# A gated expert layer computed by sorted tiles instead of densely, in a fused nine-part transformer kernel on one Trainium2 core

## The chip, the cores and the metric

One Trainium2 chip, one NeuronCore of it. A core has five engines that run side by side and wait for each other only through semaphores: PE (TensorE, matrix products into PSUM), DVE (VectorE), ACT (ScalarE), POOL (GpSimd) and SP (SyncE, which here only issues DMAs). Sixteen DMA engines move data between DRAM and SBUF. The metric is the device time of one execution in microseconds (us), as the median of several runs.

## The reference, cut to what matters

The input `x` is 64 sequences of 64 tokens of 128 values: 4096 tokens, or 32 tiles of 128 tokens. Four layers follow, each a cross attention and a feed-forward, both added to `x` through a tanh gate. The change touches the feed-forwards of layers 0 and 1 and, through the transport of `x`, the attentions of layers 1 and 2.

```python
# layer 0 feed-forward; h = layernorm(x) enters as x (its own attention comes first and is not changed)
h = _rmsnorm(x, ln2_w).reshape(-1, 128)
rprobs = softmax(h @ gate_w.T)                       # 8 experts
topw, topi = top_k(rprobs, 2);  topw = topw / topw.sum(-1)
for e in range(8):                                   # every token, weight 0 where not chosen
    g = silu(h @ w1[e].T) * (h @ w3[e].T)            # 256 wide
    out += (g @ w2[e].T) * wfull[:, e:e + 1]
return x + out
# layer 1 feed-forward ("switch"): one expert a token
route = argmax(softmax(t @ switch_w + switch_b))
h = gelu(t @ w1[e] + b1[e]);  y = h @ w2[e] + b2[e]  # 512 wide
out = y * route_prob_max
```

## The kernel before

`x` stays in SBUF as `X`, 32 tiles of 128 tokens by 128 values in float32. The program is a list of nine parts, each written separately for every engine: attention `x0`, attention `f0`, `Experts` (layer 0's gated experts), attention `x1`, `Switch`, `WholeAttention` (layer 2's), `Choices`, attention `x3`, `Mixture`. At the end of a part each engine drains and counts `part_done`; no engine begins the next part before all four compute engines have ended this one (`enter`). SP issues DMAs in program order too, and `load_late` puts transfers for later parts behind those of part 0 and part 3. Most parts go through the 32 tiles in 8 groups of 4.

**Experts** is dense. For each group of 512 tokens and each of the 8 experts it computes the 512 hidden columns of all tokens. A product of these is three products of rounded parts (`product`, L118 to L120: high by high, low by high, high by low), 4 times for an expert; then ACT's silu (L1090), DVE's multiplication (L1142), 8 products back (L1051, each a float32 product that the profile counts as two matmuls) and DVE's addition with the token's weight into `X` (L1120). The choice of the two experts (class `Route`) runs between these.

**Switch** sorts. DVE chooses an expert for each token, ranks are counted with PE, and POOL writes the 32 tiles' normalised rows to DRAM with 32 indirect DMAs, each row to its place among its expert's rows (L1503). SP reads them back in order, in four transfers (L1519). Then 39 tiles of 128 rows follow, each of one expert: PE turns the tile (L1272), multiplies it up, 128x512 (L1277), DVE adds the bias (L1455), ACT applies gelu (L1348), PE turns the 512 hidden columns back (L1284), ACT copies them (L1353), PE multiplies down (L1292), DVE adds the second bias (L1461). The expert's number comes from SBUF into a register (`value_load`, L1452 on DVE). The results go to DRAM in four transfers, 32 indirect DMAs on POOL fetch them token by token (L1508), and DVE adds them to `X`, scaled by the share.

**Attention** begins with the statistics of a group of `X` (DVE, `layer_stats`, L589 to L594), POOL's inverse root (L601), DVE's normalisation (L418), and PE's transposes, while SP loads the context (L580). **WholeAttention** does the same on 8 groups, as a loop with registers on PE, ACT, DVE and POOL. **Mixture**, not changed but for names of semaphores, already sends sorted results from its tiles straight to the output with indirect DMAs (L2254).

Of the kernel before, what the change touches and what calls it, by code (L numbers as in the profile page):

```python
# [23 lines left out]
P = 128  # L24
# [117 lines left out]
class Attention:  # L142
# [10 lines left out]
    def __init__(self, k, kind):  # L153
# [11 lines left out]
            | {n: 0 if self.rope else 8 * GROUPS for n in ("ctx0", "ctx1")})  # L165
# [238 lines left out]
    def vector(self, dve):  # L404
# [3 lines left out]
        def stats(n):  # L408
            layer_stats(dve, k, n, s["stats"])
# [134 lines left out]
    def gpsimd(self, pool):  # L544
# [13 lines left out]

        def prologue():
            layer_rstd(pool, k, 0, s, past, self.rope)  # L560
            block_keys(0, 0, range(HB // 2))
            layer_rstd(pool, k, 1, s, past, self.rope)

        def body(g, gp, first, last):
            if not last:
                block_keys(g + 1, 1 - gp, range(HB))
                layer_rstd(pool, k, g + 2, s, past, self.rope)
# [67 lines left out]
class WholeAttention:  # L635
# [6 lines left out]
    def __init__(self, k):  # L642
# [5 lines left out]
                                                                                  "values1")})  # L648

    def tensor(self, pe):  # L650
# [27 lines left out]
        def back(g, gp):  # L678
            pe.wait_ge(s["exp"], past["exp"] + g + 1)
            at_least(pe, s["PT"], g, past["PT"])  # L680
            pe_gate(pe, k)
# [4 lines left out]
        def multiply(g, gp):  # L686
# [3 lines left out]
            pe_gate(pe, k)  # L690
# [19 lines left out]
        run_groups(pe, prologue, body, lambda: None)  # L710

    def scalar(self, act):
# [30 lines left out]
        run_groups(act, prologue, body, lambda: None)  # L743

    def vector(self, dve):
        k, s, past = self.k, self.s, self.past

        def normalise(n):
            layer_stats(dve, k, n, s["stats"])
# [46 lines left out]
        run_groups(dve, prologue, body, lambda: None)  # L796

    def gpsimd(self, pool):
        k, s, past = self.k, self.s, self.past
        layer_rstd(pool, k, 0, s, past)  # L800
        with pool.Fori(1, GROUPS + 1) as g:
            layer_rstd(pool, k, g, s, past)

    def sync(self, sp):
# [7 lines left out]

        for g in range(GROUPS):
            load(g, g % 2)


class Route:
# [4 lines left out]
    def __init__(self, k, kind):  # L822
        self.k, self.kind = k, kind
        own = ("w", "wTp", "wT", "bias", "biased") if kind == "f1" else ()
        self.s, self.past = k.signals(
            {n: GROUPS for n in ("stats", "rstd", "xn", "lnT", "hT", "logits", "lg", "e", "exp") + own})
        self.E = {"f0": E0, "f1": E1, "f3": E3}[kind]
        self.weights = k.route if kind == "f3" else k.route8
        self.gate = ATT_W(k.att_w, {"f0": "gate0", "f1": "switch", "f3": "gate3"}[kind])

        self.turned = k.bank[7] if kind == "f3" else k.bank[6]
        self.logits_at = k.bank[7][:, 0:TPG * self.E]


    def turn(self, pe, n):
        k, s, past = self.k, self.s, self.past
        pe.wait_ge(s["xn"], past["xn"] + n + 1)
        at_least(pe, s["hT"], n, past["hT"])
        if self.kind == "f3":
            at_least(pe, s["lg"], n, past["lg"])  # L840
        for c in range(TPG):
            last = pe.transpose(self.turned[:, c * P:(c + 1) * P], k.xn[:, c, :], CONST(k.const, "ident"))
        last.then_inc(s["lnT"], 1)

    def logits(self, pe, n):
        k, s, past = self.k, self.s, self.past
        pe.wait_ge(s["hT"], past["hT"] + n + 1)
        at_least(pe, s["lg"], n, past["lg"])
        if self.kind == "f1":
            at_least(pe, s["biased"], n, past["biased"])  # L850
        for c in range(TPG):
            last = pe.matmul(self.logits_at[:, c * self.E:(c + 1) * self.E], k.hT[0][:, c * P:(c + 1) * P],
                             self.gate, start=True, stop=True)
        last.then_inc(s["logits"], 1)

    def keep(self, act, n):

        k, s, past = self.k, self.s, self.past
        act.wait_ge(s["lnT"], past["lnT"] + n + 1)
        at_least(act, s["logits"], n, past["logits"])  # L860
        scale = ATT_W(k.att_w, "ln2") if self.kind == "f0" else 1.0
        fn = ACT.Identity if self.kind == "f0" else ACT.Copy
        act.activation(k.hT[0][:, :], self.turned[:, :], fn, scale=scale).then_inc(s["hT"], 1)

    def exps(self, act, n):
        k, s, past = self.k, self.s, self.past
        act.wait_ge(s["e"], past["e"] + n + 1)
        width = {"f0": 2, "f1": E1, "f3": E3}[self.kind]
        act.activation(k.ex[:, :, 0:width], k.ex[:, :, 0:width], ACT.Exp).then_inc(s["exp"], 1)

    def statistics(self, dve, n):
        k, s = self.k, self.s
        dve.drain()
        if self.kind != "f0":
            layer_stats(dve, k, n, s["stats"])
            return

        for c in range(TPG):
            dve.bn_stats(k.bn[:, c, :], k.XH[:, bass.ds(n * TPG + c, 1), :].rearrange("p a n -> p (a n)"))
        dve.drain()  # L880
        for c in range(TPG):
            dve.bn_aggr(k.mv[:, c, :], k.bn[:, c, :])
        dve.drain()
        dve.tensor_tensor(k.veps[:, :], k.mv[:, :, 0], k.mv[:, :, 0], ALU.mult)
        dve.drain()
        dve.tensor_tensor(k.veps[:, :], k.veps[:, :], k.mv[:, :, 1], ALU.add)
        dve.drain()
# [109 lines left out]
def run_routed(eng, body, tail):  # L997
# [6 lines left out]
    tail()  # L1004


class Experts:

# [1678 lines left out]
```

## Time and profile before

| | us |
|---|---|
| median of 3 runs (lowest, highest) | 2009.37 (2008.95, 2011.67) |
| the profiled execution, its own time | 2008.28 |
| span of its records | 2006.4 |
| busy: PE, DVE, ACT, POOL | 1604.9, 1279.7, 743.6, 497.8 |
| mean granted TensorE clock, as a share of 2.4 GHz | 0.895 |

The profile gives for each instruction its start and duration, for each idle stretch what ended it, and the chain of work that ended last. The parts follow each other strictly, so the time is the sum of their stretches, and a change in one part counts in full if it moves the end of that part.

### The profile page before, as it was taken

The numbers are of one execution on the slowest core, as the hardware profiler recorded it, in microseconds if no ns is written. First come the engines' busy times: TensorE is split into PE (matmuls) and PEld (weight loads), VectorE is DVE, ScalarE is ACT, GpSimd is POOL, SyncE is SP. The second block draws the span as 40 slices with busy tenths as digits, with TensorE's granted clock in tenths as the row PEclk, the third lists the DMA queues.
The fourth block names the chain that finished last, engine by engine and source line by source line (L and its number), as shares of the span: only waits on it lengthen the run. The fifth ranks groups of instructions, "written<-read, shape, count | busy, mean of one in ns | idle before, by whom it ended". The sixth has DMA issues, their size and how long they took to land.

```text
span 2006.4 us, 39807 instructions
## 1 busy us (share of the span) xinstructions
PE 1604.9 (80%) x13746; PEld 1190.4 (59%) x13746; DVE 1279.7 (64%) x3472; ACT 743.6 (37%) x1317; POOL 497.8 (25%) x609
## 2 busy tenths in 40 slices
PE   5999588877999998899519626898899501999998
PEld 3666255556888886566517513455466501888887
DVE  4776477767776675787504337686778683566654
ACT  2555133442333332566115313233566101444443
POOL 3232133320000000332250141565342215111111
PEclk9999699998999998999659858799999655999999
DMA  2042000000000000022120122000000003000000
GB/s 103 12 118 94 0 1 2 1 2 1 1 0 0 0 0 11 17 77 108 67 88 27 38 57 57 1 1 11 18 17 2 10 10 118 7 10 8 9 10 8
DMA packets 36968, 56.29 MB, mean 28 GB/s; under 512 B 3382, under 2 KB 28345, under 8 KB 35648
## 3 DMA queue, kind: packets, MB, share of 16 engines
q1 hardware_dynamic: 32032, 44.79, 6.8%
q0 software_dynamic: 4768, 9.25, 1.4%
q8 instruction: 106, 1.74, 0.4%
q14 instruction: 62, 0.51, 0.1%
HBM read 38.36 MB, written 15.99 MB: 27 GB/s over the span
## 4 chain that ended last, share of the span: by engine, by line
PE 55%; DVE 16%; issue 10%; POOL 6%; DVEq 6%; ACT 3%; DMA 2%; POOLq 1%; ACTq 0%; SPq 0%
PE psum L1051 5%; PE psum L221 4%; PE psum L1896 3%; PE psum L209 3%; PE psum L197 3%; PE psum L118 3%; PE psum L120 2%; PE psum L119 2%; PE psum L1853 2%; PE psum L1852 2%; PE psum L1854 2%; PE psum L191 2%; PE psum L248 2%; DVE psum L433 2%; DVEq L432 2%
## 5 line engine op out<-in xcount | busy, mean ns | idle before, releaser
L601 POOL TENSOR_TENSOR rstd<-veps,minus_half 128x4 f32<-128x4 f32 x62 | 62.7, 1011 | 601.5 <-DVE veps L594 298.9
L431 DVE TENSOR_REDUCE top<-psum 128x16 f32<-128x1024 f32 x128 | 156.1, 1219 | 53.1 <-PE psum L197 52.7
L364 ACT ACTIVATE work<-psum 128x1024 f32<-128x1024 f32 x128 | 131.4, 1026 | 151.9 <-DVE psum L433 151.3
L555 POOL TENSOR_SCALAR work<-work,const,zero 128x512 f32<-128x512 f32 x240 | 186.5, 797 | 0.0
L357 ACT ACTIVATE work<-psum 128x512 f32<-128x512 f32 x256 | 138.8, 595 | 115.8 <-PE psum L209 115.5
L433 DVE TENSOR_TENSOR psum<-psum,top 128x1024 f32<-128x1024 f32 x128 | 157.8, 1233 | 9.9 <-issue 0.4
L221 PEld LDWEIGHTS psum<-Vblk,work 128*64 128x64 f32 x4096 | 130.2, 138 | 42.0 <-issue 22.8
L197 PE MATMUL psum<-work 64*64 64x512 f32 x1024 | 147.9, 651 | 6.1 <-issue 3.3
L209 PEld LDWEIGHTS psum<-const,work 128*128 128x128 f32 x1024 | 116.2, 143 | 60.4 <-issue 48.9
L221 PE MATMUL psum<-Vblk,work 128*64 128x64 f32 x4096 | 146.4, 224 | 5.7 <-DVE work L445 5.6
L1090 ACT ACTIVATE work<-psum 128x512 f32<-128x512 f32 x128 | 75.8, 599 | 194.9 <-PE psum L120 194.8
L209 PE MATMUL psum<-const,work 128*128 128x128 f32 x1024 | 139.1, 280 | 0.0
L1051 PEld LDWEIGHTS psum<-arena_a,work 128*128 128x128 f32 x1024 | 124.0, 192 | 5.9
L1051 PE MATMUL psum<-arena_a,work 128*128 128x128 f32 x1024 | 124.4, 275 | 0.0
L118 PE MATMUL psum<-HThigh,f_high 128*128 (+1 forms) x256 | 109.5, 428 | 17.4 <-DVE work L1142 17.4
L1142 DVE TENSOR_TENSOR work<-psum,work 128x512 f32<-128x512 f32 x128 | 85.6, 688 | 52.3 <-ACT work L1090 47.1
L2254 POOL DMA_INDIRECT out_dram<-work,arena_b x37 | 36.3, 982 | 273.9 <-DVE work L2206 264.8
L120 PE MATMUL psum<-HThigh,w_low 128*128 (+1 forms) x256 | 102.9, 402 | 0.0
L119 PE MATMUL psum<-HTlow,f_high 128*128 (+1 forms) x256 | 102.8, 402 | 0.0
L1852 PE MATMUL psum<-f_high,hx_high 128*128 (+1 forms) x259 | 99.5, 384 | 1.1 <-DVEq L112 1.1
L1853 PE MATMUL psum<-f_low,hx_high 128*128 (+1 forms) x259 | 90.6, 350 | 0.0
L1854 PE MATMUL psum<-f_high,hx_low 128*128 (+1 forms) x259 | 90.5, 349 | 0.0
(381 smaller groups left out, 3394.2 us busy)
## 6 DMA issues: line engine op xcount, KB each, us to landing
work<-ctx_t_dram SPq DMA_DIRECT2D x32, 256.0 KB, 3.1
arena_b<-f_w_dram SPq DMA_DIRECT2D x2, 2048.0 KB, 11.9
arena_a<-f_w_dram SPq DMA_DIRECT2D x2, 1984.0 KB, 20.6
arena_a<-f_w_dram SPq DMA_DIRECT2D x2, 1536.0 KB, 11.7
mixed_dram<-blank SPq DMA_DIRECT2D x3, 900.0 KB, 10.2
arena_b<-mixed_dram SPq DMA_DIRECT2D x3, 900.0 KB, 7.5
work<-f_b_dram SPq DMA_DIRECT2D x1, 2560.0 KB, 10.8
X<-x_dram SPq DMA_DIRECT2D x1, 2048.0 KB, 12.5
```

The source lines that it names most:

```text
L118: pe.matmul(out, weights[0], x[0], start=True, stop=False)
L119: pe.matmul(out, weights[0], x[1], start=False, stop=False)
L120: return pe.matmul(out, weights[1], x[0], start=False, stop=True)
L197: last = pe.matmul(k.bank[2 * (c % 2) + n][b * S:(b + 1) * S, :], k.QT[gp][rows, at:at + S], k.Kblk[gp][rows, 2 * c + b, :, :], start=not ...
L209: last = pe.transpose(k.bank[4 + half][:, p * P:(p + 1) * P], k.probs[c % 2][:, at:at + P], ident)
L221: last = pe.matmul(k.bank[6][b * S:(b + 1) * S, p * S:(p + 1) * S], k.PT[c % 2][:, p * P + b * S:p * P + (b + 1) * S], k.Vblk[gp][:, at:at ...
L357: act.activation(k.PT[c % 2][:, half * GT:(half + 1) * GT], k.bank[4 + half][:, :], ACT.Copy).then_inc(s["PT"], 1)
L431: dve.tensor_reduce(top, sc, AX_X, ALU.max)
L433: dve.tensor_tensor(sc, sc, top.unsqueeze(2).broadcast_to([P, H, S]), ALU.subtract).then_inc(s["shifted"], 1)
L555: last = pool.tensor_scalar(k.Kblk[gp][:, :, h, :], src, CONST(k.const, "head")[:, h:h + 1], k.zero[:, 0:1], ALU.mult, ALU.add)
L1051: last = pe.matmul(k.bank[4 + e % 2][:, c * P:(c + 1) * P], k.hid[e % 2][:, f, c * P:(c + 1) * P], self.down_w[:, e, f, :], start=(f == 0) ...
L1852: pe.matmul(out, x[0], k.w3_parts[0][:, bass.ds(at, cols)], start=True, stop=False)
```

## The change

1. `Experts` is replaced by `Gated`, in float32 without rounded parts. The 8 experts have fixed regions in DRAM of 4096 rows each. The 32 tiles go through the choice in 4 batches of 8 (`BATCH`). ACT normalises the rows; DVE finds the two best experts of each token, its weights, and with PE's running counts its place in both regions; each row is 128 values, 8 weights and 8 row numbers. POOL sends each tile twice, so 64 indirect DMAs (`scatter`). Then `PAIR_TILES` = 71 tiles of one expert each are fetched one by one by SP, with the address from a register, into a ring of 8. For a tile PE makes a transpose, 4 products up and 2 down; the hidden columns come out transposed, because the expert's up weights, which DVE copies to a fixed place (`fetch`), are the stationary operand. DVE scales the result by the weight, and POOL scatters it to one of two arrays in DRAM, by whether the expert is the token's first or second.
2. The next attention, `x1`, gets the two arrays added to `X`: POOL issues 16 DMAs with addition (`bring`), 2 for each group, the second of a group after the first has landed; the group's statistics wait for both.
3. `Switch` also carries each token's raw `x`, inverse deviation, shift, share and number in its row (132 values instead of 128). ACT normalises after the sort. The up weights are the stationary operand, so the transposes of the hidden columns and ACT's copies of them go; the first bias moves into 4 gelu instructions. The result is the whole new `x` of the token, and POOL scatters it tile by tile from the loop; the store, the 32 gathers and the final additions go.
4. `WholeAttention` is unrolled and loads `X` from DRAM group by group (SP). Two small matmuls a group (`pe_gate`) go.
5. Part 0's late transfers gain 17 fills of the regions with zeros: 32896 rows of 576 bytes.

```diff
-        self.program = [Attention(self, "x0"), Attention(self, "f0"), Experts(self, "f0"), Attention(self, "x1"),
+        self.program = [Attention(self, "x0"), Attention(self, "f0"), Gated(self), Attention(self, "x1"),
...
+            for n in range(lo, hi):                                   # Gated, POOL: scatter(b, lo, hi)
+                at = b * 2 * self.BATCH + n
+                pool.indirect_dma_start(k.region_dram, bass.IndirectOffsetOnAxis(slot[:, at:at + 1], 0),
+                                        self.rows(b)[:, n // 2, :], None).then_inc(s[f"g_sent{b % self.RING}"], 16)
...
+        for j in range(PAIR_TILES):                                   # Gated, SP
+            first = sp.value_load(self.at("first_row").bitcast(I32)[0:1, j:j + 1], min_val=0, max_val=E0 * REGION)
+            at_least(sp, s["Y"], j - self.READ + 1, past["Y"])
+            sp.dma_start(self.at("in")[:, at:at + GATED_ROW], k.region_dram[bass.ds(first, P), :]).then_inc(s[f"in{i}"], 16)
...
+        def fetch(j):                                                 # Gated, DVE
+            e = dve.value_load(self.owner(j), min_val=0, max_val=E0 - 1)
+            at_least(dve, s["up"], j - 1, past["up"])
+            dve.tensor_copy(self.at(f"up{j % 2}"), k.arena_a[:, bass.ds(e * 2 * F0, 2 * F0)]).then_inc(s["fetched"], 1)
+        def hidden(j):
+            dve.wait_ge(s["silu"], past["silu"] + j + 1)
+            dve.tensor_tensor(self.at(f"hid{j % 2}"), k.bank[2 + j % 2][:, F0:2 * F0], self.at(f"silu{j % 2}"), ALU.mult)\
+                .then_inc(s["hid"], 1)
+        def result(j, e):
+            dve.wait_ge(s["y"], past["y"] + j + 1)
+            dve.scalar_tensor_tensor(out=self.at("row_id").bitcast(I32)[:, i:i + 1], in0=self.at("empty")[:, j:j + 1],
+                                     scalar=float(1 << 20), in1=self.sorted(j, "id")[:, bass.ds(e, 1)], ...)
+            dve.tensor_scalar(self.at(f"out{i}"), k.bank[6 + j % 2][:, 0:P], self.sorted(j, "w")[:, bass.ds(e, 1)], None,
+                              ALU.mult)
+            dve.drain().then_inc(s["Y"], 1)
...
+        def bring(i, g):                                              # Attention x1, POOL
+            if i == 1:
+                pool.wait_ge(s[f"half{g}"], past[f"half{g}"] + 16)
+            pool.dma_start(k.X[:, at, :], k.parts_dram[i, :, at, :], accum_op=ALU.add).then_inc(...)
...
-        for t in range(TILES):                                        # Switch, POOL
-            pool.indirect_dma_start(self.rows(t), None, k.results_dram, bass.IndirectOffsetOnAxis(slot[:, t:t + 1], 0))\
-                .then_inc(s[f"back{t // 8}"], 16)
+        for j in range(SLOT_TILES):
+            i = j % self.RING
+            pool.wait_ge(s["Y"], past["Y"] + j + 1)
+            pool.indirect_dma_start(k.x_rows, bass.IndirectOffsetOnAxis(self.sorted(j, "id").bitcast(I32), 0),
+                                    self.at(f"result{i}"), None, bounds_check=B * S - 1, oob_is_err=False)\
+                .then_inc(s[f"back{i}"], 16)
```

## Rows read from the trace of the kernel before

**Rows 1.** The page: the chain of work that ended last, shares of the span.

```profile
PE 55%; DVE 16%; issue 10%; POOL 6%; DVEq 6%; ACT 3%; DMA 2%; POOLq 1%; ACTq 0%; SPq 0%
```

**Rows 2.** Stretches: length, busy PE, PEld, DVE, ACT, POOL, clock, DMA share, GB/s.

```profile
448.00:789.00 341.00, 316.21 (x1888) 276.44 (x1888) 240.54 (x850) 102.23 (x159) 8.20 (x8) 0.97 0.00 0
789.00:959.00 170.00, 148.07 (x1952) 96.91 (x1952) 125.55 (x265) 96.22 (x145) 56.57 (x77) 0.94 0.16 63
...
1043.00:1138.00 95.00, 92.99 (x585) 70.08 (x585) 38.37 (x78) 51.87 (x118) 0.00 (x0) 0.98 0.14 41
```

**Rows 3.** Timeline, starts of Mixture and Experts: start, duration, engine, line, operation.

```profile
1569.62 0.87 DVE L1986 BATCH_NORM_STATS2 bn<-X 128x6 f32<-128x128 f32 x4 [3.48 <-DMA work<-sort_dram]
...
1571.40 1.01 POOL L2241 TENSOR_TENSOR work<-work,minus_half 128x4 f32<-128x4 f32 x1 [30.25 <-DVE work L1994]
...
449.32 0.38 DVE L882 BATCH_NORM_AGGREGATE mv<-bn 128x2 f32<-128x6 f32 x4
...
1695.00 0.88 ACT L1941 ACTIVATE work<-arena_b 128x128 f32<-128x128 f32 x2 [72.16 <-DMA arena_b<-mixed_dram]
...
454.34 0.69 ACT L863 ACTIVATE hT<-psum,att_w 128x512 f32<-128x512 f32 x1 [8.39 <-PE psum L842]
...
455.08 1.87 PE L852 MATMUL psum<-att_w,hT 128*128 128x8 f32 x8 [0.84 <-ACT hT L863]
```

**Rows 4.** Timeline, POOL's indirect DMAs in Mixture, the first shown beside DVE's copies.

```profile
1652.59 1.17 POOL L2249 DMA_INDIRECT mixed_dram<-arena_b,work  x1 [0.30 <-issue]
...
1687.59 0.96 POOL L2249 DMA_INDIRECT mixed_dram<-arena_b,work  x1 [0.30 <-issue]
...
1689.93 6.21 SPq L2266 DMA_DIRECT2D arena_b<-mixed_dram  x4
```

**Rows 5.** Timeline, one of Switch's 39 tiles on PE.

```profile
1085.63 0.14 PEld L1272 LDWEIGHTS psum<-const,work 128*128 128x128 f32 x1
...
1087.15 1.06 PE L1292 MATMUL psum<-arena_b,work 128*128 x8
...
1087.93 0.14 PEld L1272 LDWEIGHTS psum<-const,work 128*128 128x128 f32 x1
```

**Rows 6.** Sources L1452, L1461, L111: durations in ns, least, median, most; first, last start.

```profile
L1452 DVEq TENSOR_LOAD <-work x39: 300/302/556, 997.8 to 1132.1; - x39
L1452 DVEq FUSED_REGOPS  x39: 190/190/207, 998.4 to 1132.4; - x39
...
L1461 DVEq FUSED_REGOPS  x39: 69/69/69, 1051.4 to 1137.0; - x39
L1461 DVE TENSOR_TENSOR work<-psum,work x39: 290/292/292, 1051.6 to 1137.1; 128x128 f32<-128x128 f32 x39
...
L111 DVE CAST HThigh<-work x8: 426/427/428, 456.3 to 730.6; 128x512 f32 x6, 128x512 fp32r<-128x512 f32 x2
```

**Rows 7.** Groups by line: DVE on 128x256 out of PSUM in WholeAttention.

```profile
L762 DVE TENSOR_TENSOR work<-psum,att_w 128x256 f32<-128x256 f32 x8 | 3.3, 418 | 2.2 <-PE psum L674 2.2
```

**Rows 8.** Timeline, from Switch's last tile to WholeAttention's first instruction.

```profile
1137.46 0.36 SPq L1523 DMA_DIRECT2D results_dram<-work  x1
...
1141.34 0.99 POOL L1508 DMA_INDIRECT work<-results_dram,work  x1 [103.60 <-DMA results_dram<-work]
...
1180.13 0.94 POOL L1508 DMA_INDIRECT work<-results_dram,work  x1 [0.30 <-issue]
...
1186.41 0.87 DVE L589 BATCH_NORM_STATS2 bn<-X 128x6 f32<-128x128 f32 x4 [1.55 <-POOLq L2316]
```

**Rows 9.** Timeline, the start of attention x1.

```profile
788.95 0.87 DVE L589 BATCH_NORM_STATS2 bn<-X 128x6 f32<-128x128 f32 x4
...
795.06 1.09 PE L238 MATMUL psum<-const,xn 128*128 128x128 f32 x4 [0.93 <-ACT work L342]
```

**Rows 10.** Timeline of SP's queue: the fills of mixed_dram in part 0.

```profile
138.15 10.40 SPq L2598 DMA_DIRECT2D mixed_dram<-blank  x4
```

**Rows 11.** Source L580: landing of the context's transfers of 256 KB.

```profile
DMA to landing us min/median/max: 2.6/2.9/12.7
```

More of the change, by code:

```diff
@@ L967, in choose0 @@
+            dve.tensor_tensor(each, self.marks(b), share.unsqueeze(3).broadcast_to([P, self.BATCH, 2, E0]), ALU.mult)
             dve.drain()
-            dve.tensor_tensor(self.weights[:, bass.ds(n * TPG, TPG), 0:E], k.pk[:, 0, :, 0:E], k.pk[:, 1, :, 0:E], ALU.add)
-        else:
-            x, xh = (v[:, bass.ds(n * TPG, TPG), :] for v in (k.X, k.XH))
-            dve.scalar_tensor_tensor(out=x, in0=xh, scalar=k.gates[:, 4:5], in1=x, op0=ALU.mult, op1=ALU.add)
-    def choose(self, dve, n, step):
-        self.choose0(dve, n, step)
@@ new lines, in residual @@
+        def residual(g):
+            at = slice(g * TPG, (g + 1) * TPG)
+            dve.scalar_tensor_tensor(out=k.X[:, at, :], in0=k.XH[:, at, :], scalar=k.gates[:, 4:5], in1=k.X[:, at, :],
+                                     op0=ALU.mult, op1=ALU.add)
+        dve.wait_ge(s["g_tables"], past["g_tables"] + 16)
+        dve.tensor_scalar(self.earlier(0), self.table("region"), 1.0 / P, None, ALU.mult)
+        statistics(0)
+        statistics(1)
+        for b in range(self.nb):
+            choose(b)
+            if b + 2 < self.nb:
+                statistics(b + 2)
+            weigh(b)
+            place(b)
@@ L990, in gpsimd @@
+        owners()
+        for g in range(GROUPS):
+            residual(g)
+        dve.wait_ge(k.loaded["f0"], 16 * k.loads["f0"])
+        owner = {}
+        for j in range(PAIR_TILES + 2):
+            if j < PAIR_TILES:
+                owner[j] = fetch(j)
+            if 1 <= j <= PAIR_TILES:
+                hidden(j - 1)
+            if j >= 2:
+                result(j - 2, owner[j - 2])
     def gpsimd(self, pool):
         k, s, past = self.k, self.s, self.past
-        layer_rstd(pool, k, 0, s, past)
@@ new lines, in gated_constants @@
+def gated_constants():
+    c = np.zeros((P, GATED_W.width), np.float32)
+    row = np.arange(P)
+    GATED_W(c, "before")[:] = row[:, None] < row[None]
+    GATED_W(c, "ones")[:] = 1.0
+    GATED_W(c, "first")[:] = E0 - np.arange(E0)[None]
+    GATED_W(c, "region")[:] = REGION * np.arange(E0)[None]
+    GATED_W(c, "start")[:] = np.arange(PAIR_TILES)[None] * P
+    GATED_W(c, "number")[:] = np.arange(E0)[None]
+    GATED_W(c, "line")[:] = np.arange(PAIR_TILES)[None] * P + row[:, None]
+    GATED_W(c, "token")[:] = row[:, None] * TILES + np.arange(TILES)[None]
+    return c
```

876 lines of the change are left out of this document (474 added, 402 removed).

## The prediction, made before the changed kernel was run

> **What bounds the kernel now.** Read the page's chain first: PE holds 55% of it, and 10% is "issue" [rows 1]. The parts are strictly one after the other, so the next view is that of the stretches. `Experts` takes 341.0 us and PE is busy in 316 of them at a granted clock of 0.97, the 2.4 GHz level: it is plainly PE's work [rows 2]. Switch's loop of 39 tiles takes 95 us with PE busy for 93 [rows 2], a tile each 2.30 us (from 1085.63 to 1087.93) [rows 5]. Around that loop only POOL moves: between the last tile's result (1137.46) and the next part (1186.41) lie 48.95 us, in which 32 gathers follow each other at 1.25 us, (1180.13 - 1141.34) / 31 [rows 8]. So the change replaces a stretch bound by PE with one that must be built from other rows, and cuts one bound by POOL.
>
> **The new gated part, step by step.** The stretch before the first scatter has nothing to cover it. SP's tables are waited for, 3.5 us as in Mixture [rows 3]. Statistics of 8 tiles, two times 0.87 and 0.38 with gaps and two short steps: 3.3. POOL's root 1.1. ACT's 8 normalisations from SBUF with a scale, two in 0.88: 3.5. Eight transposes at the lower clock, 1.09 for four [rows 9]: 2.1. Two copies of 0.69: 1.4. Eight small products, 1.87 for four [rows 3]: 3.7. The choice is 13 short DVE steps; one lies between a quarter of the four aggregates' 0.38 [rows 3] and the 0.29 of 128 columns [rows 6]; with its drain I take 0.25, so 3.3. PE's nine rank products and DVE's statistics of batch 2 and weights run beside each other, about 4.8; the places 0.8; POOL's start 0.8. Sum 28.3.
>
> POOL then sends 64 tiles. One indirect DMA takes 0.96 and 0.30 to the next [rows 4], so 64 × 1.26 = 81, and two roots between them 2.3. DVE needs about 9 us for a batch and POOL 20, so the later batches, and the 8 additions of the residual into `X`, hide under POOL. The last scatter lands 2.3 after its start (1687.59 to 1689.93) [rows 4], 1.1 more than its pitch. Together 84.4. SP reads a register (0.5), issues, and waits for the data, 2.9 as for the context [rows 11]: 3.8.
>
> Now the 71 tiles, on each engine:
> - PE: 4 float32 products of 128x128 took 1.06 [rows 5]; six are 1.6, the transpose 0.14: 1.8 us.
> - DVE, in order and with a drain ahead of the register load: load 0.30 and its register steps 0.19 and 0.02, then one step of 0.07 for each address that hangs on the register, three [rows 6]; the copy of 512 columns 0.43 [rows 6]; the multiplication on 256 columns 0.42 [rows 7]; the row number 0.17, between the same two rows; the scaling 0.28, near L1461's 0.29 [rows 6]; four gaps and the drain 0.35. Sum 2.37 if nothing overlaps; I take 2.3, since a register step can run beside the instruction before it.
> - POOL 1.26 [rows 4]; SP 0.5 + 0.35 + a step, about 1.0; ACT a copy and a silu, about 0.8.
>
> So DVE paces the loop, at 2.3, with PE busy for three quarters. 70 × 2.3 = 161, and the first tile's own way through all engines, cold and with an activation table to load, 6. After the last result: scatter and its landing 2.5, drain and part change 0.9. The part is 28.3 + 84.4 + 3.8 + 161 + 6 + 3.4 = 286.9 for 341.0: **-54.1**.
>
> Its bounds: 1.8 a tile if DVE's register work hides fully (PE paces), -35; 2.8 if the register load starts only after the drain has ended and every step stands alone, as at the first of them, where 0.6 lie from the load's start to its register steps (997.8 to 998.4) for 0.3 at the last [rows 6], +35. Scatters at 1.17 each time instead of 0.96 [rows 4]: 64 × 0.21 = +13. The stretch before them is good to -5 and +7.
>
> **Attention x1.** Its statistics now wait for two additions into `X`, one after the other, each POOL's 1.3 of issue and a landing. No row shows a DMA that adds. The nearest is the plain transfer of the same 256 KB, 2.9 (least 2.6, most 12.7) [rows 11]. I take it, since both move the same bytes into SBUF: two steps of 4.1 make 8.2. Before, PE turned the first group 6.1 us after the part's start (788.95 to 795.06), waiting for the keys of the context, not for the statistics [rows 9]; statistics, root and normalisation take 4 of it. Now it turns it at 8.2 + 4 = 12.2: **+6.1**. Later groups have 170 / 8 = 21 us each [rows 2] for two additions, so they hide, and POOL's 2.6 of issue a group fits beside its 57 us busy of 170 [rows 2]. At 12.7 each, the start costs 17 more.
>
> **Switch.** The end: scatters run beside the loop (1.26 in a tile's 2.3), so after the last result remain 2.5 and 0.9, then the first group's `X` from DRAM, 3.4. 6.8 for 48.95 [rows 8]: **-42.1**. POOL's copies of raw rows add 0.6 ahead. In the loop PE drops four transposes, but an up product from a stationary copy is four of 128x128, and PE stays at 1.06 + 1.06 + 0.14 = 2.26. DVE comes to 2.2 by the rows above (load 0.51, copy 0.43, transposed tile 0.28, two result steps 0.29 each with a drain), ACT to about 2.1 (one normalisation of 0.44, four gelus that I estimate at 0.3, from a quarter of the 0.69 on 512 columns [rows 3] and a start, a load). With three engines so near each other I take 2.45 for 2.30 (bounds 2.25 and 2.8): 39 × 0.15 = **+5.9**, from -2 to +20.
>
> **Hidden.** The fills, 32896 × 576 B = 18.9 MB: SP pushed 3.3 MB in 10.4 us [rows 10], so 60 us from about 152 on, behind the weights; the first scatter needs them at 476. If that cover were gone, they would cost their 60. `WholeAttention`'s unrolling changes no step of its chain (DVE's and POOL's); the loads of `X` are issued right after PE's last product of a group, about 4 us ahead of the statistics, and land in 3: 0, at most +5.
>
> **Sum.** -54.1 + 6.1 - 42.1 + 0.6 + 5.9 = -83.6. From the profiled execution's 2008.3 this gives 1924.7; the median of the runs was 1.1 above it: **1926**.
>
> **A page that speaks against it.** In Mixture an indirect DMA met DVE's copies from SBUF to SBUF and took 1.17 instead of 0.96 [rows 4]. The Trainium skill, page "SBUF — State Buffer", section "A bandwidth-pool intuition that's wrong (but worth ruling out)", says that a DMA whose descriptors GpSimd writes goes from about 620 ns to about 3100 ns beside a DVE copy, because the two share a port pair under a lock. By that, an estimate, a scatter in both loops would take 2.5 more, 3.8 a tile, and the time would be near 2085 (71 × 1.5 and 39 × 1.35 more). The row shows a twelfth of that.
>
> **The rivals.**
> - *PE paces the gated loop*, at 1.8. For it: DVE's register steps stand on its queue, not on its datapath. Against it: the drain ahead of the load leaves nothing to overlap with. 1926 - 35 = 1891. Chance 0.17.
> - *Register work paces it*, 2.8 to 3.1, on DVE or as SP's load with an address into DRAM, which no row shows. Both loops suffer: 71 × 0.6 + 39 × 0.25 = 52: 1978. Chance 0.17.
> - *Slower: scatters restart on DVE's copies.* If POOL's 0.96 must find a gap in DVE's copies and starts again when it meets one, it gets through in one tile's time of two: 4.6 a tile, 71 × 2.3 = 163 and 39 × 2.2 = 84, 2173. It decides from 3.5 us a tile in the gated loop on. For it: the lengthened scatter; against it: its size [rows 4], and gaps of 1.9 between copies. This is the page's rule as a mechanism here. Chance 0.03.
> - *Slower: additions are slow.* If an adding DMA takes D, x1 needs 16 D: beyond 16 us each the gain is gone (16 × 16.3 = 170 + 84 + 6). At 12.7 it is 203 for 170, 1970. Chance of beyond 16: 0.03.
> - *The forecast*, DVE at 2.1 to 2.6 a tile: 0.58, range 1908 to 1950. The last 0.02 is for a part that gains nothing.
>
> About 0.2% is what a measurement of this kernel can tell from no change. Faster: 0.17 + 0.17 + 0.58 = 0.92; slower 0.06; same 0.02. The range runs from the first rival's 1891 with a shorter start, 1882, to the second's 1978 with 7 more for the scatters: 1985.
>
> **What would show it.** The 71 tiles spaced 2.3 us, DVE's idle time before `fetch` near zero and PE waiting for DVE; 64 scatters in 81 to 84 us from about 476; x1's first statistics 8 us after the part's start; less than 8 us between Switch's last result and WholeAttention's first statistics; 39 tiles at 2.3 to 2.6. Wrong if SP's transfers come slower than a tile each 2.3, if the additions take over 10 us, or if the clock falls in a loop that leaves PE idle for a quarter.

## The result: 1906.65 us for 2009.16, and the profile after

The changed kernel takes 1906.65 us (median of 4 runs, 1905.69 to 1911.15), the kernel before 2009.16 on the same chip (2006.44 to 2011.67). The ratio over all runs is 0.9494, 95% interval 0.9475 to 0.9514. The forecast was 1926 with a range of 1882 to 1985; the gain is 102.5 us where 83.6 were forecast. The profiled execution took 1906.98, its span is 1905.2, 101.2 less than before.

The chain on the page of the changed kernel, beside [rows 1]: PE's share falls from 55% to 46%, POOL's and DVE's rise.

```profile
PE 46%; DVE 19%; issue 10%; DVEq 9%; POOL 9%; ACT 3%; DMA 3%; POOLq 1%; SPq 0%; ACTq 0%
```

Stretches of the changed kernel, columns as in [rows 2]: the gated part in five (up to the first scatter, the scatters, the first tile, the loop, the end), attention x1, Switch in three, and last WholeAttention with Choices.

```profile
448.00:477.00 29.00, 14.71 (x66) 13.88 (x66) 14.29 (x82) 7.40 (x21) 3.43 (x3) 0.56 0.03 9
477.00:562.00 85.00, 22.49 (x104) 22.20 (x104) 32.27 (x122) 7.83 (x23) 65.59 (x66) 0.50 0.16 55
562.00:573.00 11.00, 6.62 (x37) 6.22 (x37) 1.60 (x5) 3.81 (x8) 0.00 (x1) 0.59 0.21 55
573.00:712.00 139.00, 115.53 (x887) 101.29 (x887) 75.52 (x277) 50.92 (x135) 68.61 (x70) 1.00 0.24 66
712.00:723.00 11.00, 0.00 (x0) 0.00 (x0) 0.00 (x0) 0.00 (x0) 0.98 (x1) 0.61 0.00 0
723.00:902.00 179.00, 148.17 (x1952) 96.66 (x1952) 127.04 (x265) 96.38 (x145) 70.45 (x93) 0.91 0.31 83
902.00:983.00 81.00, 24.73 (x110) 23.39 (x110) 27.80 (x131) 5.58 (x10) 44.02 (x48) 0.52 0.12 39
983.00:1075.00 92.00, 83.88 (x663) 79.75 (x663) 49.17 (x155) 61.16 (x196) 37.39 (x38) 0.92 0.20 53
1075.00:1084.00 9.00, 0.00 (x0) 0.00 (x0) 0.00 (x0) 0.00 (x0) 0.98 (x1) 0.57 0.01 0
1084.00:1297.00 213.00, 174.84 (x944) 105.44 (x944) 152.97 (x477) 71.39 (x123) 92.02 (x82) 0.89 0.11 30
```

Two of these rows are ends in which nothing runs but one scatter: 11 us after the gated loop and 9 after Switch's. In the gated loop the granted clock stayed at 1.00, the 2.4 GHz level, with PE busy for 115.5 of 139 us; the fall that the prediction named as a sign of being wrong did not come. Against the forecast, from exact starts in the two timelines:

| part | before | after | difference | forecast |
|---|---|---|---|---|
| gated experts (448.0 to 723.0) | 341.0 | 275.0 | -66.1 | -54.1 |
| attention x1 | 170.5 | 179.4 | +8.9 | +6.1 |
| Switch up to its sorted tiles | 79.6 | 80.3 | +0.7 | +0.6 |
| Switch's loop, to its last result | 98.4 | 92.0 | -6.4 | +5.9 |
| last result to WholeAttention's statistics | 48.9 | 11.9 | -37.0 | -42.1 |
| WholeAttention and Choices from there | 211.5 | 210.1 | -1.4 | 0 |
| all that follows | 608.5 | 608.5 | 0 | 0 |

Both loops are faster than forecast, both ends and x1's start slower. PE's rows for one tile of Switch's loop, 2.07 from one up product to the next:

```profile
1059.91 1.11 PE L1389 MATMUL psum<-work 128*128 128x128 f32 x8
...
1060.87 1.06 PE L1397 MATMUL psum<-arena_b,work 128*128 x8
...
1061.84 0.30 PE L1382 MATMUL psum<-const,work 128*128 128x128 f32 x1
...
1061.98 1.12 PE L1389 MATMUL psum<-work 128*128 128x128 f32 x8
```

One tile of the gated loop in the timeline (start, duration, engine, line, operation; the wait behind it):

```profile
621.38 1.13 PE L953 MATMUL psum<-work 128*128 128x128 f32 x8 [0.28 <-issue]
621.52 0.15 DVE L1186 SCALAR_TENSOR_TENSOR work<-work 128x1 int32<-128x1 f32 x1
621.59 0.34 DVE L1189 TENSOR_SCALAR work<-psum,work 128x128 f32<-128x128 f32 x1
...
622.74 0.98 POOL L1253 DMA_INDIRECT parts_dram<-work  x1 [0.99 <-DVEq L1191]
...
622.81 0.43 DVE L1172 COPY work<-arena_a 128x512 f32 x1 [0.87 <-PE psum L953]
...
623.15 0.42 DVE L1178 TENSOR_TENSOR work<-psum,work 128x256 f32<-128x256 f32 x1
...
623.34 1.13 PE L953 MATMUL psum<-work 128*128 128x128 f32 x8 [0.28 <-issue]
623.48 0.15 DVE L1186 SCALAR_TENSOR_TENSOR work<-work 128x1 int32<-128x1 f32 x1
```

PE's up products start at 621.38 and 623.34, 1.96 apart, the second 0.10 after DVE's copy has ended. The copy seems to wait 0.87 for PE's L953; but by the program (`fetch` waits for `up`, j - 1) what it needs of PE is the tile two back, which PE had long finished. The chain through the same tile shows what fills that gap, work of DVE's queue (each piece: start, duration, what):

```profile
622.04 0.32 DVEq L1170
622.36 0.03 issue
622.39 0.19 DVEq L1170
...
622.69 0.07 DVEq L1172
```

From the end of the scaling (621.93) to the copy (622.81) lie the register load, its steps and the step of one address. The instructions themselves follow each other at 0.34, 0.33, 0.07 and 0.34, less than their durations of 0.43, 0.42, 0.15 and 0.34: each starts before the one ahead has ended. 1.08 + 0.88 = 1.96.

The end of the gated part and x1's start, in the chain of the changed kernel:

```profile
712.19 2.10 DMA parts_dram<-work
...
714.49 8.49 POOLq L2443
...
723.56 5.21 DMA X<-parts_dram
728.77 0.28 issue
729.05 4.35 DMA X<-parts_dram
```

L2443 is the drain with which POOL ends each part. x1's first statistics start at 733.49, 10.5 after the part's start, and its first transposes at 738.88, 15.9 after it, where before it was 6.1 [rows 9]. The page has the landing of the adding transfers:

```profile
X<-parts_dram POOLq DMA_DIRECT2D x16, 256.0 KB, 5.4
```

The same end in Switch's chain, in place of the gathers of [rows 8]:

```profile
1075.46 2.13 DMA next_dram<-work
...
1077.76 5.86 POOLq L2443
1083.63 2.88 DMA X<-next_dram
1086.61 0.29 DVE bn L607
```

### The profile page after: what moved, and what is told of

The parts are those of the page before. It is cut to its first block, busy times and chain, and to the rows that moved or that the text cites. A ratio compares the mean times of both kernels' runs of the same rounds, so it can differ in the third digit from the quotient of the medians.

```text
span 1905.2 us, 38892 instructions
## 1 busy us (share of the span) xinstructions
PE 1440.6 (76%) x12997; PEld 1070.9 (56%) x12997; DVE 1167.0 (61%) x3156; ACT 720.3 (38%) x1423; POOL 656.0 (34%) x771
## 3 DMA queue, kind: packets, MB, share of 16 engines
q1 hardware_dynamic: 71808, 66.83, 12.1%
## 4 chain that ended last, share of the span: by engine, by line
PE 46%; DVE 19%; issue 10%; DVEq 9%; POOL 9%; ACT 3%; DMA 3%; POOLq 1%; SPq 0%; ACTq 0%
PE psum L222 4%; PE psum L210 4%; PE psum L2023 3%; PE psum L198 3%; PE psum L192 3%; PE psum L1980 3%; PE psum L1979 3%; PE psum L1981 3%; PE psum L249 2%; POOL region_dram L1240 2%; DVE psum L436 2%; DVEq L435 2%; PE psum L267 2%; DVEq L1170 2%; PE psum L2006 2%
## 5 line engine op out<-in xcount | busy, mean ns | idle before, releaser
L358 ACT ACTIVATE work<-psum 128x512 f32<-128x512 f32 x256 | 138.8, 595 | 114.6 <-PE psum L210 114.3
L619 POOL TENSOR_TENSOR rstd<-veps,minus_half 128x4 f32<-128x4 f32 x54 | 54.7, 1014 | 248.7 <-DVE veps L612 232.6
L555 POOL TENSOR_TENSOR gate<-gate 128x1 f32<-128x1 f32 x32 | 7.0, 217 | 278.4 <-ACT work L343 172.1
L953 PE MATMUL psum<-work 128*128 128x128 f32 x568 | 81.7, 288 | 21.5 <-issue 15.9
L1253 POOL DMA_INDIRECT parts_dram<-work x71 | 69.6, 980 | 82.0 <-DVEq L1191 78.9
L953 PEld LDWEIGHTS psum<-work 128*128 128x128 f32 x568 | 70.4, 195 | 35.2 <-issue 31.3
L2082 ACT ACTIVATE work<-psum 128x512 f32<-128x512 f32 x74 | 44.2, 598 | 111.9 <-PE psum L1981 111.9
L446 DVE RECIPROCAL rsum<-psum 128x16 f32<-128x16 f32 x128 | 32.3, 253 | 79.8 <-PE psum L222 79.8
L2320 DVE TENSOR_TENSOR work<-psum,arena_b 128x512 f32<-128x512 f32 x74 | 51.2, 692 | 46.6 <-PE psum L1981 46.1
```

The source lines that it names most:

```text
L358: act.activation(k.PT[c % 2][:, half * GT:(half + 1) * GT], k.bank[4 + half][:, :], ACT.Copy).then_inc(s["PT"], 1)
L953: last = pe.matmul(k.bank[2 + j % 2][:, f * P:(f + 1) * P], self.at(f"up{j % 2}")[:, f * P:(f + 1) * P], self.at(f"xT{j % 2}"), start=True ...
```

## The experiments

After the result the theory was: DVE's queue paces the gated loop as forecast, with a smaller sum; PE paces Switch's; POOL's last drain costs by what POOL sent; adding makes x1's transfers longer. Rivals: PE paces the gated loop, with its own register load; the drain is a fixed price; it is not adding but three transfers at once. Ratios are to the kernel before, measured beside each on the same chip; the changed kernel has 0.9494. Differences from the changed kernel are of medians from different chips; by the ratios they come out some 2 us otherwise.

### Drains inside POOL's loops

```diff
         for j in range(PAIR_TILES):
             i = j % self.BACK
+            if j % 10 == 0:
+                pool.drain()
             pool.wait_ge(s["Y"], past["Y"] + j + 1)
```

and the same in Switch's loop.

> In the changed kernel POOL's drain at the end of a part took 8.48 us after the gated part (135 indirect DMAs of POOL in it), 5.85 after Switch (71) and 1.15 after WholeAttention (none). This kernel adds a drain on POOL ahead of every tenth result scatter of both loops, where POOL has 0.97 us idle a tile. Theory A: a drain costs 1.1 us and about 0.055 to 0.066 for each indirect DMA since the one before; then both last drains fall to about 1.2 to 1.8, the gated part ends 6.5 to 7 us earlier, Switch 4 to 4.5, and the time is 10 to 11 us less. The drains inside take 1.8 each with at most three tiles of buffers used, and move nothing. Theory B: it is a fixed price of a part that ends with DMAs just landed; then the last drains stay at 8.5 and 5.9 and the time is the same, or a few us more.

Measured: 1894.17 us, 0.9436 (0.9420 to 0.9452), 12.5 less than the changed kernel; the span of the profiled execution is 1896.5, only 8.7 less. The two parts themselves, from the end of one part's drains to the next, are 6.3 and 4.9 shorter (268.3 for 274.6, 176.3 for 181.2), together the 10 to 11 that were forecast; parts that the edit doesn't touch took over 2 us longer in this execution. The part's last drain, source L2447, in that kernel (durations in ns, least, median, most):

```profile
L2447 POOLq DRAIN  x1: 126/126/126, 716.5 to 716.5; - x1
```

8.48 have become 0.13 behind one scatter since the drain before, and Switch's 5.85 have become 0.78 behind nine. A drain's price hangs on what POOL has sent since the last one, so theory A's kind holds and B falls. Its slope doesn't: the drains after ten scatters took 2.8 to 3.0 each, their last scatter's own time included, where 1.8 was expected, and the 0.13 and 0.78 lie below the 1.1 that was to be the least. The first of the drains inside, behind the 64 scatters of the rows, ends 5.3 after the last of them (561.4 to 566.7), while the first tile is on its way. The last one stands ahead of the last scatter and holds it up by some 2 us.

### The gated loop without DVE's register load

```diff
-            e = dve.value_load(self.owner(j), min_val=0, max_val=E0 - 1)
+            e = j % E0
...
-                                     scalar=float(1 << 20), in1=self.sorted(j, "id")[:, bass.ds(e, 1)], op0=ALU.mult,
+                                     scalar=0.0, in1=self.table("line")[:, j:j + 1], op0=ALU.mult,
```

> DVE loads no expert number in the gated loop: weights and result columns go by the tile's number, and the result rows by a table, so the values are not the reference's and the work per tile is the same but for the register load. In the changed kernel a tile takes 1.95 us, of which the chain on DVE is 0.49 of register load and its steps, 0.07 for each address. Theory A, DVE's queue paces the loop: a tile falls to PE's own sum by start to start distances, 0.96 + 0.45 + 0.15 to 0.3, so 1.6 to 1.75, and the time by 15 to 24 us. Theory B, PE paces it with its own register load ahead of the transpose (0.5 hidden or not): a tile stays at 1.9 to 1.95 and the time within 3 us.

Measured: 1877.83 us, 0.9359 (0.9344 to 0.9375). The 71 result scatters, first to last start: 571.6 to 684.0, 1.61 a tile, in the changed kernel 573.0 to 712.2, 1.99 over all. The time is 29 less (27 by the ratios), more than the 15 to 24 expected, which were reckoned from 1.95 a tile. PE's side of a tile now:

```profile
641.14 1.12 PE L953 MATMUL psum<-work 128*128 128x128 f32 x8
...
642.10 0.61 PE L961 MATMUL psum<-arena_a,work 128*128 x4
...
642.55 0.27 PE L946 MATMUL psum<-const,work 128*128 128x128 f32 x1
...
642.65 1.09 PE L953 MATMUL psum<-work 128*128 128x128 f32 x8
```

Here PE starts its up products 0.10 after the transpose and waits for nothing: its own sum is 1.5 to 1.6, its register load hidden. SP's fetches keep up with 1.61 a tile too. Theory A holds, B falls. DVE's drain is still in this kernel: by itself it costs nothing here; it costs where a register load stands behind it.

### 256 more columns on DVE in each gated tile

```diff
+            dve.tensor_copy(self.at("past_end")[:, j % 2 * F0:(j % 2 + 1) * F0], k.arena_a[:, bass.ds(e * 2 * F0, F0)])
             dve.tensor_copy(self.at(f"up{j % 2}"), k.arena_a[:, bass.ds(e * 2 * F0, 2 * F0)]).then_inc(s["fetched"], 1)
```

> DVE copies 256 more columns a tile in the gated loop, into a scratch tile that nobody reads; no result changes. Theory A, DVE paces the loop: its copy and its address step come on top, 0.25 to 0.4 a tile, so 2.2 to 2.35 a tile and 18 to 28 us more. Theory B, PE paces it: DVE has 0.87 idle ahead of each copy by the profile's waits, which takes the copy in, and the time stays within 3 us. If scatters restart on DVE's copies, they lengthen from the present 0.98 to over 1.2 with half as many columns more; by the theory of two ports that share little they stay below 1.0.

Measured: 1920.92 us, 0.9575 (0.9559 to 0.9591), 14 more than the changed kernel; the scatters from 572.1 to 724.2, 2.17 a tile, 0.18 more. The added copy takes 0.29 and the next starts 0.21 after it: again the distance of starts counts, and I had reckoned with duration and address step. A holds, but the size lies under the least that was expected (0.25 a tile, 18 us). The scatters stayed at 0.977.

### The gated loop without the drain on DVE

```diff
-                              ALU.mult)
-            dve.drain().then_inc(s["Y"], 1)
+                              ALU.mult).then_inc(s["Y"], 1)
```

> The drain at the end of each tile's result on DVE is left out and its signal put on the scaling itself, in the gated loop alone. In the changed kernel the register load of the next tile starts 0.11 us after the scaling has ended (0.34 long), and ends what PE waits for. Theory A, DVE's queue paces the loop and the load can run beside the scaling: a tile falls by about 0.3, to PE's own 1.6 to 1.75, and the time by 14 to 24 us. Theory C, the register load waits for the engine's own pending work even without a drain: a tile stays at 1.9 to 1.95. Theory B, PE paces it: the same as C.

Measured: 1880.77 us, 0.9376 (0.9361 to 0.9392), 26 less than the changed kernel (24 by the ratios; 14 to 24 were expected). The scatters run from 572.8 to 687.1, 1.63 a tile. DVE's row in the timeline, the scaling at 640.28 (0.34 long) ahead of it:

```profile
640.98 0.43 DVE L1172 COPY work<-arena_a 128x512 f32 x1 [0.36 <-issue]
```

0.70 lie between the starts of scaling and copy, for 1.22 in the changed kernel: the load starts at 640.21, ahead of the scaling, and runs beside it. So theory A holds and C falls: the drain was what kept the register work in line. The 1.63 a tile are within 0.02 of what PE alone needs (1.61 in the kernel without the load).

### Order of x1's additions

```diff
-            for g in range(3):
-                bring(0, g)
-            for g in range(2):
-                bring(1, g)
+            bring(0, 0)
+            bring(1, 0)
+            bring(0, 1)
+            bring(1, 1)
+            bring(0, 2)
```

> POOL issues x1's additions as (first array, group 0), (second, 0), (first, 1), (second, 1), (first, 2) in place of the three of the first array ahead. In the changed kernel group 0's two additions end 5.2 and another 4.35 us after they are issued; three transfers are under way during the first and two during the second. Theory A, they share the path: alone each lands in 3 to 4 us, x1's first statistics come 2 to 3.5 us earlier, and the time falls by as much, if the later groups, whose additions are then issued after waits, still hide. Theory B, an adding DMA of 256 KB takes 4.2 to 5.2 by itself: the first statistics come at most 0.5 us earlier (one issue of POOL's 0.9 less is not on the path), and the time stays.

Measured: 1910.44 us, 0.9514 (0.9501 to 0.9527); the interval overlaps the changed kernel's, and the profiled span is 3.7 longer. From its chain and its timeline:

```profile
724.76 5.16 DMA X<-parts_dram
...
730.81 5.39 DMA X<-parts_dram
```

```profile
736.49 1.72 POOL L569 DMA_DIRECT2D X<-parts_dram  x2 [4.52 <-DMA X<-parts_dram]
737.59 1.68 POOL L620 TENSOR_TENSOR rstd<-veps,minus_half 128x4 f32<-128x4 f32 x1
```

The first addition has the path to itself and takes 5.16, nearly the 5.21 of the changed kernel: theory B, in the main. The seven traces with three under way give 4.94 to 6.09 for it, and first statistics 10.5 to 12.1 after the part's start; the two with the order by groups give 5.16 and 5.35, and 10.6 and 10.4. So sharing may cost up to 1 us, but an addition alone doesn't land in theory A's 3 to 4. And POOL, waiting 4.52 for group 1, had two issues (1.72 together) ahead of group 0's root, whose input was there 1.7 after the statistics' start at 734.74, at 736.4. That is a wait that I put in. x1 took 181.6 us here and 182.3 in the other kernel with this order, 178.4 to 181.2 in the seven with the old one.

### Plain transfers in place of the adding ones

```diff
-            k.parts_dram[i, :, at, :], accum_op=ALU.add)
+            k.parts_dram[i, :, at, :])
```

> The additions into X are plain transfers from the same places to the same places in the same order, so attention x1 sees other values than the reference's. Theory A, adding costs: plain ones land in about 2.9 us as the context's do, x1's first statistics come 3.5 to 4 us earlier, and the time falls by as much. Theory B, what costs is POOL's queue or three transfers at once: they land in 4.2 to 5.4 still, and the time stays within 1 us.

Measured: 1905.26 us, 0.9486 (0.9472 to 0.9501). The landings on source L569:

```profile
DMA to landing us min/median/max: 3.1/3.3/8.4
```

3.3 for 5.4, and POOL issues one in 0.57 for 1.00. The first statistics start 8.2 after the part's start (722.13 to 730.33), just what the prediction had with its plain row, for 10.5 with the adding ones. So adding costs about 2 us a transfer: theory A for the mechanism. x1 got 4.0 shorter (175.4 for 179.4), but the whole only by 1.4, inside its interval. The rest went in parts that the edit doesn't touch: `Choices` and attention x3 took 3.0 longer than in the changed kernel's execution (145.5 and 169.9 for 144.1 and 168.3), about what they take in most of these traces.

### Switch and WholeAttention alone

The kernel before, with the classes `Switch` and `WholeAttention`, their tables and `next_dram` of the changed one; `Experts` and x1 as before. Of its long diff only the arrays in DRAM are shown:

```diff
-        self.sorted_dram = nc.dram_tensor("sorted_dram", (SLOT_TILES * P, D), F32).ap()
-        self.results_dram = nc.dram_tensor("results_dram", (SLOT_TILES * P, D), F32).ap()
+        self.sorted_dram = nc.dram_tensor("sorted_dram", (SLOT_TILES * P, SW_ROW), F32).ap()
+        self.x_dram = nc.dram_tensor("next_dram", (P, TILES, D), F32).ap()
```

> The kernel before with Switch and WholeAttention alone as after the change (Experts and attention x1 as before, no region fills). By the two traces these two parts took 438.4 us (959.5 to 1397.9) before and 394.3 (902.4 to 1296.7) after. Theory A, the two halves of the change are independent: 44 us less than before, 0.978 of it, and the rest, 57, belongs to the gated part and x1. Theory B, part of Switch's gain comes from what lies ahead of it (TensorE's granted clock, transfers under way): under 40 or over 48 less.

Measured: 1964.70 us, 0.9781 (0.9766 to 0.9796), 43.3 less than before. The halves are independent; 59 of the 102 belong to the gated part with x1. The end of Switch is there as in the full change, a drain of 5.87 with it:

```profile
1133.36 2.12 DMA next_dram<-work
1135.65 5.87 POOLq L2340
1141.55 2.87 DMA X<-next_dram
```

### Switch's loop without DVE's register load

```diff
-            e = dve.value_load(self.owner(j), min_val=0, max_val=E1 - 1)
+            e = j % E1
```

> DVE loads no expert number in Switch's loop and takes weights and down bias by the tile's number: other values than the reference's, the same work but for the register load. Theory A, PE paces this loop: in the changed kernel it is busy for 65.2 of 67.5 us at full clock, and the tile's 2.1 us are its sum by start to start distances (0.96 + 0.96 + 0.14 to 0.2); the tile stays at 2.1 and the time within 2 us. Theory B, DVE's chain of two steps with drains and a register load paces it, as it does in the gated loop: the tile falls to 1.9 or less and the time by 8 us or more.

Measured: 1904.53 us, 0.9490 (0.9475 to 0.9506). Its 39 result scatters run from 997.8 to 1073.0, 1.98 a tile for 2.06 (997.1 to 1075.5); the same loop takes 2.03 to 2.06 in the other traces. So nearly all is PE's, 0.05 to 0.08 a tile hangs on DVE's register load: theory A.

### Towards a faster kernel

Three edits together: no drain on DVE, drains on POOL, additions by groups.

> The changed kernel with three edits together: no drain at the end of a gated tile's result (alone it gave 26 us), POOL's drains ahead of every tenth result scatter in both loops (12), x1's additions in the order by groups (0 to 3.5). If they are independent: 1906.7 - 26 - 12 - 0 to 3.5 = 1865 to 1869. Rival: POOL has 0.65 idle a tile where a tile takes 1.63, and a drain of 2.9 us every tenth tile no longer hides behind the six result buffers: 7 drains by up to 2.9 - 3 x 0.65 = 1 us, 1870 to 1876.

Measured: 1872.73 us, 0.9325 (0.9310 to 0.9339). Then the order of the additions as it was:

> The changed kernel with two edits: no drain at the end of a gated tile's result, and POOL's drains ahead of every tenth result scatter in both loops; x1's additions in their old order, since the order by groups cost 3 us by the traces (group 1's second addition, waited for on POOL, stood ahead of group 0's root). If it is so, the time is 1872.7 - 3 = 1869 to 1870. If the three edits differ from their sum for another reason (POOL's drains no longer hidden in the faster loop), it stays at 1872 to 1874.

Measured: 1872.91 us, 0.9326 (0.9314 to 0.9339). The medians show no difference, and the intervals, 2.5 to 3 us to each side, couldn't show one of 3 us. By the traces x1 did get 3.0 shorter (179.3 for 182.3), with 0.9 longer in the gated part and small amounts elsewhere. By the spans the sum fits better than by the medians: 1905.2 - 26.6 (no drain on DVE) - 8.7 (POOL's drains) = 1869.9, and this kernel's is 1871.1. The gated part alone, 24.8 and 6.3 shorter with one edit each, is 30.2 shorter with both: 0.9 is lost there. POOL's drains inside now take 2.8 to 4.2 us with 0.65 idle a tile; the rival for a small part.

Next, group 0 added by DVE from two plain loads (shown is DVE's side; SP issues the two loads ahead of the context's, and POOL's two additions for group 0 go):

```diff
+            if self.kind == "x1" and n == 0:
+                for i in range(2):
+                    dve.wait_ge(s[f"part{i}"], past[f"part{i}"] + 16)
+                    dve.tensor_tensor(k.X[:, 0:TPG, :], k.X[:, 0:TPG, :],
+                                      ATT_BUF(k.work, f"attn{i}").rearrange("p (c n) -> p c n", c=TPG), ALU.add)
+                    dve.drain()
```

> As the kernel with the two edits, and group 0 of x1 is not added by DMAs: SP loads its rows of both arrays as plain transfers into the two attention buffers, unused at this point, and DVE adds them. By the rows: SP's issue 0.4, landing 3 to 4 (two at once), two additions of 128x512 at 0.4 to 0.7 with drains, so first statistics about 5.5 us after the part's start in place of 10.5, and the time 3 to 5 us less, 1865. Rival: x1's first groups are then held by the context's transfer and keys (first transposes of the kernel before 6.1 us after the start, waiting for the keys), since SP's two loads go ahead of the context's: 1 to 2 us less at most.

Measured: 1867.64 us, 0.9296 (0.9283 to 0.9308), 5.3 less than the kernel with the two edits. The first statistics start 4.6 after the part's start (691.31 to 695.91), where that kernel had 11.9; but the first transposes come at 14.6 for 17.3, and x1 is only 2.4 shorter (176.9 for 179.3). The rest of the 5.3 isn't x1's. What held the group was neither the keys nor the loads: POOL waited for an addition of group 1 ahead of group 0's root. Last, group 1's second addition behind group 0's root:

```diff
-            for g in range(2):
-                bring(1, g)
             layer_rstd(pool, k, 0, s, past, self.rope)
+            bring(1, 1)
```

> As the kernel whose first group is added by DVE, with group 1's second addition issued after group 0's root and not ahead of it. In that kernel POOL waited 6.28 us for group 1's first addition to land, and took up group 0's root at 700.59, 3.1 us after its input was ready (697.48). If that wait is on the path, the first transposes come 3 us earlier and the time falls by 2 to 3, to 1865. Rival: what comes next, the context's keys (first product of the context at 698.67, ACT's copy to 701.5), holds the group by then, and the time falls by less than 1.

Measured: 1867.91 us, 0.9293 (0.9280 to 0.9306), the same time. x1 itself is 4.3 shorter than in the kernel ahead of it (172.6 for 176.9), its first transposes come 10.3 after its start for 14.6, and now wait for ACT's copy of the context's keys, as the rival had it; but in this execution the gated part began 2.7 later (its tables at 450.26 for 447.56), in stretches that the edit doesn't touch, and over five runs nothing is to be told from no change. DVE's normalisation ahead of these transposes, in the kernel before this one and in this one:

```profile
701.95 3.91 DVE L428 TENSOR_SCALAR xn<-X,mv,rstd 128x128 f32<-128x128 f32 x4 [4.47 <-POOL rstd L630]
...
701.61 1.12 DVE L428 TENSOR_SCALAR xn<-X,mv,rstd 128x128 f32<-128x128 f32 x4 [1.16 <-POOL rstd L629]
```

The first lies beside POOL's multiplications on 512 columns (701.80, 3.21 for four), the second only beside the issue of a DMA.

Either of the last two beats the changed kernel by 39 us and the one before by 140.

## Why the prediction was right, and which terms were off

The direction and the mechanism of the main term were right: DVE's queue, with the register load behind the drain, paces the gated loop. The number is less of a hit than it looks. 1906.65 lies inside the whole range, but just below the 1908 to 1950 given for DVE's pace, and 1.99 a tile below its 2.1 to 2.6; it is nearer to the first rival's 1891 (16 away) than to 1926 (19). Only the experiments tell the two apart. And that it came within 1% is partly luck: 34 us too much in the two loops stood against 13 too little at the two ends and 3 in x1. The range's lower end, 1882, is 4 below what its terms give (1891 with a start 5 shorter is 1886).

**The gated part.** Up to the first scatter 28.9 (448.0 to 476.85), forecast 28.3. The 64 scatters: 1.26 each as forecast, with two roots that cost 4 together and not 2.3; with the landing 86.1 for 84.4. First fetch 2.9 for 3.8, first tile 6.4 for 6. So far every term within 2 us.

**The loop: the mis-sized term.** 70 tiles took 139, not 161, and this alone is 22 us. That DVE paces it was right, shown from three sides: with less on DVE's queue a tile falls to 1.61 or 1.63, with more it rises to 2.17. What failed is the sum of 0.43, 0.42, 0.17 and 0.28 with "four gaps and the drain 0.35". I added durations and gaps; in the rows neighbours on DVE overlap, and from start to start the four take 1.08 where I had 1.30, the gap with the drain 0.11, and of three address steps only one stands in line. The register load with its steps was right: 0.51 forecast, 0.53 in the chain. "PE busy for three quarters" became 83%. The first rival (PE at 1.8, 1891) was wrong in its mechanism, and its own sum had the same fault: PE alone needs 1.6.

The Trainium skill, page "VectorE: DVE Perf Modes", section "Two Vector instructions with no wait between them", says on which conditions an instruction starts only when every earlier one of the engine has finished; where none holds, it need not wait. The trace agrees: 0.34 from start to start behind a copy of 0.43.

**Switch's loop.** "PE stays at 1.06 + 1.06 + 0.14 = 2.26" and then 2.45 for "three engines so near each other" both failed. From start to start PE's parts are 0.96, 0.97 and 0.14 in the rows above, and the tile came down from 2.30 to about 2.1 with the four transposes gone. (Over all 38 steps it is 2.25, by the starts of L1461 in [rows 6], to 2.06; the 2.30 of one tile was a little high as a base.) PE bounds it: it is busy for 65.2 of the loop's last 67.5 us, and no more than 0.08 a tile is DVE's. That three engines so near each other would add 0.15 was wrong. -6.4 for +5.9: 12 us, the second largest error, and of the same kind.

**The two ends.** "Drain and part change 0.9" was the step that failed. It took 8.5 after the gated loop and 5.9 in Switch, 12.6 more than forecast together. The row was there: the last one of [rows 8] says that WholeAttention waited 1.55 for POOL's drain after DVE's last work, which puts that drain's end 5.3 behind the last gather's. I had read it as the part change.

**x1's start.** +8.9 for +6.1. "I take 2.9, since both move the same bytes" failed: an adding transfer lands in 5.4, and at the head the two steps took 10.5 from the part's start for 8.2; with plain transfers the forecast 8 was met. Another 1.5 came from DVE's normalisation, which took 2.58 for four tiles beside POOL's multiplications and 1.12 without them (the kernel before, and the last experiment). The later groups hid, as forecast; beyond the landings at its head I haven't split the rest.

**Hidden work.** The fills took 74 us (152.8 to 227.3 on SP's queue) and not 60, and lay hidden 250 us ahead of their use. WholeAttention's start waited 2.9 for `X` where 3.4 were forecast, its loop cost nothing.

**The two slow rivals.** Scatters didn't restart on DVE's copies: 0.98 in the loop with a copy of 512 columns in each tile, 0.96 in the stretch before it, 0.98 with 768 columns. The Trainium skill, page "SBUF — State Buffer", section "A bandwidth-pool intuition that's wrong (but worth ruling out)", has about 3100 ns beside a DVE copy for 620 alone; this kernel's rows don't show it, and the measured time, 1906.65 and not near 2085, decides. The additions hold 5.4, far from 16.

By the spans the sum was off by 17.6 us: -22 and -12 in the loops, +13 at the two ends, +3 in x1, and small terms, all of them read from the two traces; the experiments test the cause of each of the four, not its exact size.

## What to carry to other kernels

Sum a loop's engine from start to start, not by durations: on DVE and PE neighbours overlap by 0.1 each, and that was a good part of the 34 us too much over 110 tiles. Look for a drain ahead of a register load: it puts the load in line, and a signal on the last instruction instead was worth 24 to 26 us. And where POOL has sent many DMAs, its next drain is a term of its own, to be paid early in a stretch in which POOL is idle.

## What the runs showed of the hardware

- POOL's drain at a part's end, by the indirect DMAs that it had issued since the drain before, all landed: 135 gave 8.48 us, 71 gave 5.85, 69 gave 5.69, nine 0.78, one 0.13; none 1.12 to 1.15. It grows with their number, but not in proportion, and what it does in that time isn't shown.
- A DMA of 256 KB that adds into SBUF lands in 5.4 us and takes POOL 1.00 to issue; the plain one on the same queue 3.3 and 0.57. The first of three under way landed in 4.94 to 6.09, one alone in 5.16 and 5.35.
- DVE's register load takes 0.30 to 0.63 us (mostly 0.31) and its steps 0.19; behind a drain they stand in line, without it they run beside the instruction ahead.
- DVE's normalisation of four tiles took 1.12 us alone, 2.58 and 3.91 beside POOL's multiplications on 512 columns at x1's start. It isn't so beside all of POOL's arithmetic: beside its root on 4 columns at Switch's start four tiles took 1.10 (905.70). That POOL is slowed in turn isn't shown. POOL's scatters kept their 0.96 to 0.98 beside DVE's copies.
